# A row sum by transposes on TensorE and a reduction on VectorE, in a graph network's tail, with the orders of all engines relaid

### Which function is being tuned?

```python
def _L0_gnn_ref(x, adj, mask, weight, w_ih, w_hh, b_ih, b_hh):
    A = (adj != 0).astype(x.dtype)
    h = x
    for l in range(weight.shape[0]):                 # 5 layers
        m = jnp.einsum('bnd,de->bne', h, weight[l])
        agg = jnp.einsum('bij,bid->bjd', A, m)
        h = _gru_cell(agg, h, w_ih, w_hh, b_ih, b_hh)
    return h * mask[..., None]

def _L1_gnn_ref(x, adjacency, epsilon, W1, b1, rms_weight, W2, b2):
    def _rmsnorm(h, w, eps=1e-6):
        var = jnp.mean(jnp.square(h), axis=-1, keepdims=True)
        return h * jax.lax.rsqrt(var + eps) * w
    neighbor_sum = jnp.einsum('bnm,bmd->bnd', adjacency, x)
    agg = epsilon * x + neighbor_sum
    h = jnp.einsum('bnd,dh->bnh', agg, W1) + b1      # 128 -> 512
    h = jax.nn.silu(_rmsnorm(h, rms_weight))
    return jnp.einsum('bnh,hd->bnd', h, W2) + b2

h = jnp.maximum(_layernorm(x), 0.0)
x = x + _L0_gnn_ref(h, adj, nodemask, ...)
h = jnp.maximum(_layernorm(x), 0.0)
x = x + _L1_gnn_ref(h, adj, ...)
```

### What does the change do?

The product of `gram_prod` with ones, four matmuls of one column, becomes four transposes through the identity into 512 columns of the same bank. DVE then sums each graph's 128 columns from PSUM with one `tensor_reduce` and adds the epsilon in the step that was there. `ms_ready` now counts twice per tail: the first count, after the reduction, frees the bank for chunk 0; the second lets POOL take the power. Nearly all numbers of the three order tables are changed; of those, the lines of these steps and of the layer are shown.

```diff
@@ orders of the tail (AT_TAIL), lines that name the steps of the change @@
-    back=0, sums=28, gram=34, mean_sq=36, rows=40, chunk0=39, chunk1=48, chunk2=55, chunk3=61,
+    back=0, sums=24, gram=32, mean_sq=37, rows=41, chunk0=40, chunk1=46, chunk2=56, chunk3=61,
...
-    x1=8, stats1=11, seen1=12, moments1=13, sums_lo=35, gram_prod=38,
-    mean_sq_read=39, norm0=49, norm1=55, norm2=61, norm3=71, out=96, stats0=14, seen0=21, moments0=30,
+    x1=11, stats1=14, seen1=14, moments1=15, sums_lo=37, gram_prod=40,
+    mean_sq_read=48, norm0=52, norm1=57, norm2=66, norm3=73, out=96, stats0=20, seen0=26, moments0=28,
...
-    silu0=47, silu1=53, silu2=59, silu3=68, x1_b2=24, pow1=7, pow_ms=35, pow0=26, lo0=55,
+    silu0=43, silu1=45, silu2=54, silu3=59, x1_b2=15, pow1=2, pow_ms=29, pow0=18, lo0=49,
...
@@ orders of a layer (AT_LAYER): all @@
-    hidden_r_hi=6, hidden_r_lo=12, agg_of_hi=6, agg_of_lo=8, input_r=13, input_n=16, hidden_n=18, gate_z=23,
+    hidden_r_hi=0, hidden_r_lo=12, agg_of_hi=7, agg_of_lo=7, input_r=12, input_n=17, hidden_n=17, gate_z=22,
-    agg_hi=6, sigmoid_r=12, sigmoid_z=23, tanh=22, state_hi=31,
+    agg_hi=8, sigmoid_r=14, sigmoid_z=24, tanh=23, state_hi=33,
-    agg_lo=13, reset=24, add_input=25, z_state=34, mix=34, new_state=34, edges=30,
+    agg_lo=18, reset=27, add_input=28, z_state=37, mix=37, new_state=38, edges=34,
-    state_lo=32,
+    state_lo=22,
-    flip_hi=26, flip_lo=26,
+    flip_hi=37, flip_lo=37,
@@ -213,6 +214,7 @@
         ln_minus_mean, ln_shift = pair("ln_minus_mean", [GRAPHS]), pair("ln_shift", [GRAPHS])
         sum_parts, sums = [one("sum_parts", [2, COLS], F16), agg_parts[last]], [one("sums", [COLS]), w1_rms]
         gram_prod, rms_rows = [one("gram_prod", [COLS]), state[last]], pair("rms_rows", [COLS])
+        mean_sum = pair("mean_sum", [GRAPHS])
         mean_sq, rms = pair("mean_sq", [GRAPHS]), pair("rms", [GRAPHS])
         spare = [[rgate[last], reset_hn[last], npre[last], ncand[last]], [nmix[last], state0[last], w1_in, rms_w_rows],
                  [state_parts[last], node_parts[last], node0_parts[last], state0_parts[last]]]
@@ -533,7 +535,7 @@
                     pool.tensor_tensor(ln1_parts[k][:, LO, :], ln_out[1 + k][:, :, :].rearrange("p g d -> p (g d)"),
                                        ln1_parts[k][:, HI, :], ALU.subtract).then_inc(ln1_lo[k], 1)
                 if in_tail(m, q, "pow_ms"):
-                    pool.wait_ge(ms_ready[k], o + 1)
+                    pool.wait_ge(ms_ready[k], 2 * o + 2)
                     pool.tensor_tensor(rms[k][:, :], mean_sq[k][:, :], minus_half[:, :], ALU.pow)\
                         .then_inc(rms_ready[k], 1)
                 for c in range(CHUNKS):
@@ -871,7 +873,10 @@
                 if in_tail(m, q, "mean_sq_read"):
 
                     dve.wait_ge(tail_stage[k], 4 * o + MS)
-                    dve.tensor_scalar(mean_sq[k][:, :], tail_q[k][:, 0:GRAPHS], minus_b1_norm[:, 0:1], b1_norm_eps[:, 0:1],
+                    dve.tensor_reduce(mean_sum[k][:, :], tail_q[k][:, :].rearrange("p (g d) -> p g d", g=GRAPHS),
+                                      AXIS.X, ALU.add).then_inc(ms_ready[k], 1)
+                    dve.wait_ge(ms_ready[k], 2 * o + 1)
+                    dve.tensor_scalar(mean_sq[k][:, :], mean_sum[k][:, :], minus_b1_norm[:, 0:1], b1_norm_eps[:, 0:1],
                                       ALU.max, ALU.add).then_inc(ms_ready[k], 1)
                 for c in range(CHUNKS):
                     if in_tail(m, q, f"norm{c}"):
@@ -1095,8 +1100,8 @@
 
                     pe.wait_ge(gprod_ready[k], o + 1)
                     for g in range(GRAPHS):
-                        ins = pe.matmul(tail_q[k][:, g:g + 1], gram_prod[k][:, g * P:(g + 1) * P], ones[:, 0:1],
-                                        start=True, stop=True)
+                        ins = pe.transpose(tail_q[k][:, g * P:(g + 1) * P], gram_prod[k][:, g * P:(g + 1) * P],
+                                           ident[:, :])
                     ins.then_inc(tail_stage[k], 1)
                 if in_tail(m, q, "rows"):
 
@@ -1111,7 +1116,7 @@
                         if c == 0:
                             if is_first(m, 0):
                                 pe.wait_ge(dve_made, W1_READY)
-                            pe.wait_ge(ms_ready[k], o + 1)
+                            pe.wait_ge(ms_ready[k], 2 * o + 1)
                         elif chunk_bank(m, c) is chunk_bank(m, c - 1):
                             pe.wait_ge(normed_ready[k], CHUNKS * o + c)
                         elif c == CHUNKS - 1:
```

More of the change, by code:

```diff
@@ L7 @@
 ACT = mybir.ActivationFunctionType
+AXIS = mybir.AxisListType
 F32 = mybir.dt.float32
@@ L60 @@
+    state_lo=22,
+    flip_hi=37, flip_lo=37,
 )
 AT_TAIL = dict(
-    back=0, sums=28, gram=34, mean_sq=36, rows=40, chunk0=39, chunk1=48, chunk2=55, chunk3=61,
-    project0=69, project1=74, project2=79, project3=86,
-    spread1=9, spread0=29, relu1=14, sums_hi=26, copy_rows=40, sigmoid0=45, sigmoid1=51, sigmoid2=57, sigmoid3=68,
-    hi0=54, hi1=62, hi2=70, hi3=77, node_hi0=43,
-    x1=8, stats1=11, seen1=12, moments1=13, sums_lo=35, gram_prod=38,
-    mean_sq_read=39, norm0=49, norm1=55, norm2=61, norm3=71, out=96, stats0=14, seen0=21, moments0=30,
@@ L71 @@
-    norm0_in=39, node_lo0=51,
-    silu0=47, silu1=53, silu2=59, silu3=68, x1_b2=24, pow1=7, pow_ms=35, pow0=26, lo0=55,
[L74 to L82, removed]
@@ L83 @@
-    mask_turn=28, gram_parts=48, w1_lo=30, w2_lo=64,
-    w1_rms=40, load_res0=64, load_x0=62,
+    back=0, sums=24, gram=32, mean_sq=37, rows=41, chunk0=40, chunk1=46, chunk2=56, chunk3=61,
+    project0=69, project1=73, project2=82, project3=85,
+    spread1=10, spread0=27, relu1=15, sums_hi=26, copy_rows=44, sigmoid0=47, sigmoid1=54, sigmoid2=61, sigmoid3=69,
+    hi0=58, hi1=64, hi2=70, hi3=73, node_hi0=42,
+    x1=11, stats1=14, seen1=14, moments1=15, sums_lo=37, gram_prod=40,
+    mean_sq_read=48, norm0=52, norm1=57, norm2=66, norm3=73, out=96, stats0=20, seen0=26, moments0=28,
@@ new lines @@
+    norm0_in=45, node_lo0=50,
+    silu0=43, silu1=45, silu2=54, silu3=59, x1_b2=15, pow1=2, pow_ms=29, pow0=18, lo0=49,
+    lo1=58, lo2=63, lo3=70, state0=43,
+    load_adj=8, load_res=8, load_x=41, store=120, flip_first=43,
+    add_eps=21, adj_hi=45, adj_lo=33, flip_adj=64, ln1_hi=17, ln1_lo=8,
+    product1=0, product2=3, product3=27, product4=37, turn_w1=17, make_gram=45,
+    w_agg_hi1=5, w_agg_hi2=5, w_agg_hi3=32, w_agg_hi4=34, w1T_copy=34, w1_hi=18, w2_hi=30,
+    w_agg_lo1=33, w_agg_lo2=43, w_agg_lo3=45, w_agg_lo4=60, edges1=30, edges2=28, columns=6,
@@ L85 @@
+    mask_turn=28, gram_parts=61, w1_lo=34, w2_lo=58,
+    w1_rms=50, load_res0=32, load_x0=62,
 )
 AT_LAST = dict(
[L87 to L90, removed]
@@ L91 @@
-    silu3=123, x1_b2=19, pow1=1, pow_ms=41, lo0=76, lo1=77, lo2=124, lo3=129, load_res=52, store=111, ln1_hi=2,
-    ln1_lo=12,
+    back=0, sums=15, gram=28, mean_sq=31, rows=37, chunk0=40, chunk1=42, chunk2=48, chunk3=56, project0=75,
+    project1=94, project2=97, project3=105, spread1=2, relu1=6, sums_hi=20, copy_rows=42, sigmoid0=46, sigmoid1=50,
+    sigmoid2=87, sigmoid3=117, hi0=49, hi1=121, hi2=129, hi3=129, x1=0, stats1=0, seen1=2, moments1=2, sums_lo=37,
+    gram_prod=37, mean_sq_read=43, norm0=56, norm1=65, norm2=69, norm3=81, out=117, silu0=36, silu1=49, silu2=54,
@@ L93 @@
+    silu3=67, x1_b2=99, pow1=2, pow_ms=26, lo0=49, lo1=73, lo2=92, lo3=122, load_res=72, store=113, ln1_hi=16,
+    ln1_lo=10,
 )
```

### Where does the old version spend its time?

How to read it: one execution, slowest core, us unless ns; L and a number is a source line. 1 busy time by engine, 2 the same in 40 slices (tenths; PEclk the granted TensorE clock), 3 DMA queues, 4 the chain that set the end, 5 groups by cost and what they waited for, 6 DMA issues and landing times.

```text
span 1062.9 us, 21915 instructions
## 1 busy us (share of the span) xinstructions
PE 1012.7 (95%) x7254; PEld 564.0 (53%) x7254; DVE 950.9 (89%) x2072; ACT 805.8 (76%) x1484; POOL 789.1 (74%) x712
## 2 busy tenths in 40 slices
PE   5898999999999999999999999999999999998966
PEld 2354555555555555555555555555555555554534
DVE  5899999999999999999999999999999999987753
ACT  3667787778878778887877888787788878776744
POOL 1344877888787788878777887777788777777847
PEclk8999999999999999999999999999999999999978
DMA  5543244235334423433442343344234333322210
GB/s 141 99 87 83 61 101 99 61 80 104 85 70 98 99 59 79 104 84 71 96 99 61 78 104 84 72 96 99 63 75 104 84 65 85 87 51 52 49 41 20
DMA packets 277976, 85.81 MB, mean 81 GB/s; under 512 B 209968, under 2 KB 277680, under 8 KB 277936
## 3 DMA queue, kind: packets, MB, share of 16 engines
q1 hardware_dynamic: 275936, 85.31, 36.1%
q10 hardware_dynamic: 2000, 0.01, 0.1%
HBM read 26.81 MB, written 8.39 MB: 33 GB/s over the span
## 4 chain that ended last, share of the span: by engine, by line
PE 70%; DVE 17%; issue 5%; DMA 4%; POOL 2%; ACT 2%; SPq 0%; DVEq 0%; ACTq 0%; POOLq 0%
PE b_g L986 37%; PE b_p L1130 7%; PE b_a L986 7%; PE b_a L997 5%; PE b_q L986 4%; DMA first_state_parts<-first_node_parts 3%; PE b_q L1098 3%; DVE nmix L826 3%; DVE reset_hn L806 2%; PE b_q L1080 2%; DVE b_a L820 2%; DVE ln_out L781 2%; DVE normed L882 2%; DVE first_node_parts L786 1%; PE b_q L1068 1%
## 5 line engine op out<-in xcount | busy, mean ns | idle before, releaser
L986 PE MATMUL b_g<-state_parts,w_state 128*128 128x512 f16 x1152 | 317.9, 380 | 4.4 <-DVE reset_hn L806 2.4
L986 PE MATMUL b_g<-agg_parts,w_agg 128*128 128x512 f16 x960 | 260.7, 379 | 7.8 <-DVE agg_parts L800 4.1
L543 POOL TENSOR_TENSOR normed<-normed,sigm 128x512 f32<-128x512 f32 x120 | 159.4, 1329 | 52.4 <-ACT sigm L681 52.3
L515 POOL TENSOR_TENSOR state_parts<-state,state_parts 128x512 f16<-128x512 f32 x128 | 148.7, 1162 | 57.9 <-ACT state_parts L652 57.7
L986 PEld LDWEIGHTS b_g<-state_parts,w_state 128*128 128x128 f16 x1152 | 104.3, 99 | 135.4 <-DVE reset_hn L806 26.7
L644 ACT ACTIVATE ncand<-npre,bih_in 128x512 f32<-128x512 f32 x160 | 115.1, 719 | 62.4 <-DVE npre L813 61.9
L986 PEld LDWEIGHTS b_g<-agg_parts,w_agg 128*128 128x128 f16 x960 | 93.3, 98 | 124.3 <-DVE agg_parts L800 15.3
L547 POOL TENSOR_TENSOR active_parts<-normed,active_parts 128x512 f16<-128x512 f32 x120 | 139.7, 1164 | 10.8 <-ACT active_parts L685 10.8
L635 ACT ACTIVATE rgate<-b_g,gate_bias 128x512 f32<-128x512 f32 x160 | 109.3, 683 | 47.9 <-PE b_g L986 47.9
L986 PE MATMUL b_a<-agg_parts,w_agg 128*128 128x512 f16 x480 | 130.4, 381 | 0.0
L806 DVE SCALAR_TENSOR_TENSOR reset_hn<-b_g,hn_bias,rgate 128x512 f32<-128x512 f32 x160 | 118.9, 743 | 5.4 <-PE b_g L986 5.3
(11 more groups left out here) (180 smaller groups left out, 1799.0 us busy)
## 6 DMA issues: line engine op xcount, KB each, us to landing
xin<-in_x_dram SPq DMA_DIRECT2D x32, 256.0 KB, 3.2
adj_in<-in_adj_dram SPq DMA_DIRECT2D x32, 256.0 KB, 3.1
out_dram<-xout SPq DMA_DIRECT2D x32, 256.0 KB, 2.6
xres<-in_x_dram SPq DMA_DIRECT2D x30, 256.0 KB, 3.4
node_parts<-state_parts SPq DMA_TRANSPOSE x256, 2.4
w_in<-in_L_gnn_W_dram SPq DMA_DIRECT2D x2, 256.0 KB, 4.8
adjT_parts<-adj_parts SPq DMA_TRANSPOSE x32, 3.3
w1T<-in_x_dram SPq DMA_DIRECT2D x2, 256.0 KB, 3.0
```

Source lines behind the costliest of these rows:

```text
L515: pool.tensor_tensor(new[:, LO, :], state[s][:, :], new[:, HI, :], ALU.subtract).then_inc(h_lo[s], 1)
L543: pool.tensor_tensor(normed[c][k][:, :], normed[c][k][:, :], sigm[c][k][:, :], ALU.mult)\
L986: ins = pe.matmul(out[:, :], w[:, wp, g * P:(g + 1) * P], parts[:, ap, :], start=(first and k == 0), stop=(last and k == len(which) - 1))
```

### How fast was the old version?

| | |
|---|---|
| median of 3 runs | 1065.25 us (1064.41 to 1065.75) |
| profiled execution | 1064.69 us, span 1062.9 us |
| PE busy | 1012.7 us, 95% |
| DVE busy | 950.9 us, 89% |
| ACT busy | 805.8 us, 76% |
| POOL busy | 789.1 us, 74% |
| chain that ended last | PE 70%, DVE 17%, issue 5%, DMA 4% |

### What happened to the run time?

Change in run time: +1.2%.

| | before | after |
|---|---|---|
| median | 1065.01 us (1064.41 to 1065.75) | 1078.12 us (1077.58 to 1078.72) |
| ratio | | 1.0123, 95% interval 1.0111 to 1.0135 |
| profiled execution, span | 1064.69 us, 1062.9 us | 1077.58 us, 1075.8 us |
| PE busy | 1012.7 us, 95% | 994.4 us, 92% |
| DVE busy | 950.9 us, 89% | 972.0 us, 90% |

The kernel became 1.2% slower. Busy and idle times are those of the same stretch, over the same number. The period grew by 0.345 us, which over 30 tails is 10 us of the 13; the rest lies in tails outside the window and in the last 25 us.

A forecast was written before the change was run, and what follows sets the result against it. The prediction took PE to set the pace, with DVE a close second. It summed 1065.25 - 13.4 (PE's saving) + 5 (waits) + 1 (last tails) to about 1058 us, range 1047 to 1071 us.

The forecast's parts named there:

- What the change saved on PE: PE's order per tail: four transposes at 0.49 us replace the product with ones at 0.91, giving back 0.42 us, 13.4 over 32 tails.
- What the change adds on DVE: DVE's order per tail: a reduction of 128x512 f32 from PSUM, estimated at 684 ns; 0.7 us per tail, 22 us in all.
- That DVE would still fit, and the waits would cost 5 us: DVE beside PE: idle share falls from 5.5% to about 2.2%, still fits; waits between them give back 5 us.
- That the relaid order would fill DVE's wait ahead of the mean square: DVE ahead of the mean square: the new order, reading it later, may fill 18.5 us of idle time.
- That the last tails cost 1 us: Last tails, chain from gram to rows with little beside it: grows by 0.7 less 0.42 us each, 1 us counted.
- The way to the other side: DVE becomes the bound, PE waits out the reduction every tail: 9 us added, about 1074 us; slower by over 0.2%: chance 0.23.

### Why was the prediction wrong?

**The main cause.** The kernel went from 1065.0 to 1078.1 us, slower by 1.2%, where 1058 us was forecast. The reduction lengthened a stretch of DVE's order that had next to no room: from `gram_prod` to norm 0, the first `normed` step, which scales chunk 0 of the hidden layer. PE depends on both ends of this stretch: it makes the input of `gram_prod`, and the chunks and rows of the hidden layer wait for what DVE does in it. With the order tables of the kernel after and the product with ones, that stretch lasts 6.42 us with one gap of 0.21 us, the period of a tail (from one `gram_prod` to the next) is 30.60 us, PE is idle 0.20 us of it, and the kernel takes 1058.5 us. With the transposes and the reduction it lasts 7.11 us without a gap, the period is 31.30 us, PE idles 1.11 us, and the kernel takes 1078.1 us: both grew by 0.7 us, the price of one reduction. With a step over four columns in place of the reduction, all else as in the kernel after, the kernel took 1062.0 us. That the place counts shows in one pair of kernels, both with the reduction moved ahead of `ln_out`, four steps of the stretch that belong to another group (1080.1 us): computing `ln_out` for one graph of four took 0.8 us per tail out of this stretch and brought the time to 1056.8 us; computing the output and the edges for one graph of four, which lie elsewhere in DVE's order but for the edges of one tail in three, took 0.5 us out and brought it only to 1078.1 us.

**What the change saved on PE (forecast 0.42 us per tail).** The mechanism was right, the size too large. The four transposes hold PE's order for 0.44 us, and the products held it for 0.91 us in the tail that was read before, for 0.81 us in the new orders. PE's busy time fell by 0.56 us per tail, from 30.76 to 30.20 us, but most of that came with the new orders, which with the products have 30.39 us; the form saved 0.19 us there and 0.29 us in the orders of before. And the saving was worth nothing, as PE then waited for DVE and POOL. With the reduction cut to four columns PE worked 0.31 us less per tail than with the products in the same orders and the kernel was still slower, 1062.0 us against 1058.5, as PE waited 11.5 us instead of 2.2 for the power between 200 and 850 us.

**What the change adds on DVE (forecast 0.7 us per tail).** Right: 685 ns for the reduction, and 0.72 us more DVE work per tail.

**That DVE would still fit, and the waits would cost 5 us (forecast).** This is the step that failed. It compared the work added with the idle share of the whole period (1.71 us of 30.96), as if idle time could be used wherever it lay. DVE did absorb part: its idle time fell to 1.33 us. But PE's idle time rose from 0.19 to 1.11 us per tail, 0.92 us, or 28 us over 30 tails instead of 5. The Trainium skill, Perfetto Trace Analysis, section Identifying the Most-Contended Engine, takes an engine's occupancy as a fair measure of how close VectorE is to its limit. The trace agrees only stretch by stretch: DVE reads 90% over the span and 96% between 200 and 850 us, and shows no idle time in the stretch that decides.

**That the relaid order would fill DVE's wait ahead of the mean square (forecast as room regained).** The wait did go, from 18.5 to 2.1 us, and the new orders are good by themselves: with the product with ones they make the kernel 0.7% faster (1058.5 us). That this is close to the 1058 us forecast is luck: it is another kernel. The orders alone had brought DVE's wait ahead of the mean square down to 3.6 us, so the room was used up before the reduction came.

**That the last tails cost 1 us (forecast).** From DVE's product for the mean square of the last tail to the end of the span it took 24.5 us instead of 21.4, 3.1 us more. The new orders with the product show 24.8 us there and the old orders with the new form 21.5 us, so this part comes from the orders and not from the form.

**The way to the other side (forecast: DVE becomes the bound, 1074 us).** It named nearly the right mechanism, PE waiting out the reduction in every tail, among the outcomes that had a chance of 0.23 together, and with too low a price: it counted 0.28 us net per tail, while the period grew by 0.345 us in the steady part. Against the new orders with the old form, which were faster than the kernel before, the new form costs 0.7 us per tail.

**The explanations that fell.** That the reduction merely stood in the wrong place, behind `ln_out`: moved ahead of it, the kernel took 1080.1 us, as PE now waited 0.56 us in the tail read for norm 0, whose input chunk 1 overwrites. That the length of the chain from `gram_prod` over the mean square and the power to the rows decides alone: a reduction that feeds nothing, placed beside the step that makes the output in the kernel with the products and the new orders, left this chain as it was and cost 10.8 us. That DVE's total work alone decides: 0.5 us less of it, nearly all outside the stretch, gave 4.7 us in the kernel after, where 0.5 us in every one of 30 tails would be 15, and 1.9 us, hardly more than the noise, once the reduction was ahead.

**What stays open.** The stretch is not the only place where DVE holds PE up: the reduction beside the output step lies outside it and still costs 10.8 us. There PE's waits for `reset_hn`, a step of the layers on DVE, rose from 1.7 us in 7 waits to 6.2 us in 28 between 200 and 850 us, which is 0.2 us of the 0.37 us per tail; PE is also busy 0.17 us more, and that is not explained. The relief inside the stretch and the one outside differ in size too (0.8 and 0.5 us), and with `ln_out` done earlier ACT's wait for it (10.9 us between 200 and 850 us) went too; neither was tried apart. In the orders of before the form costs 8.8 us (1074.4 us against 1065.6 on the same chip), less than the 19.6 us in the new orders. DVE had a gap of 0.55 us ahead of the mean square there, of which the reduction filled 0.40 us, so the stretch grew by only 0.33 us and the period by 0.35 us. Whether some other order makes the new form pay was not tried.

### What carries over to other kernels?

In this kernel two engines, busy 99% and 95% of the steady part in fixed orders, were coupled: work saved on one was gained only if the other could follow in the same stretch, and work added was paid in full where the other engine depends on both ends of a stretch with next to no gap. Before moving work from the fullest engine to the next, lay the timelines of both side by side, from the step that the moved work follows to the next step that the fullest engine waits for, and look for a gap there; here idle time elsewhere in the period did not pay for the added step. And when a change of form comes with a new order, measure both apart: here the new order was worth 0.7% with the old form, and the new form cost 1.9% in the new order and 0.8% in the old one.

### What did the runs show of the hardware?

- Independent DVE steps of 0.68 us overlap at their ends and start 0.60 us apart (615.02 and 615.62 us in the kernel after). The reduction, whose result the next step waits for through a semaphore, holds DVE 0.73 us (613.50 to 614.23): 0.13 us more than a reduction of the same shape whose result nothing reads, placed beside the output step, where the next step started 0.60 us after it (600.37 and 600.97 us).
- The f32 reduction from PSUM took 685 ns, no more than the elementwise steps on the same bank (680 ns). The Trainium skill, VectorE: DVE Perf Modes, section Rules for kernel authors, calls `tensor_reduce` the slowest operation of DVE and expects no faster mode for it; the measured time agrees in so far as the reduction was no faster than the elementwise steps, and differs in that it was no slower than they are on f32 from PSUM.
- The f32 transposes through the identity took 278 ns each in the mean by the records, and four held PE's order for 0.44 us, as they overlap. The Trainium skill, TensorE: Matmul & The Clock Gate, section Part 4: PE-mode transpose, gives about 275 ns for one of 128x128 in bf16 inside a kernel; the f32 ones of this trace agree with that duration. Four f32 products with one column of ones came as eight passes, while the four f32 transposes came as four, and held the order for 0.81 us (600.75 to 601.56 us, new orders) to 0.91 us (606.96 to 607.87 us, before).
